# Own units every 7th of the stream, variances closed in groups, and the last unit of the partly kept batch loaded behind the 220th and kept on chip

## The chip, the cores and the metric

One Trainium2 chip. The program runs on all 8 cores at once, each with its own copy of the loop and its own share of the output; no core talks to another. Times are device microseconds (us) of the slowest core. A profile is one execution taken by the hardware profiler; its span goes from the first to the last instruction of a core. Engines are named as in the profile: PE is TensorE, PEld its weight load, DVE is VectorE, ACT ScalarE, POOL GpSimd, SP SyncE.

## What is computed

`x` is 16 x 64 x 256 x 256 float32. The output is `x` plus a 1x1 convolution of the group-normalised `x`, with the activations quantised by one scale for the whole tensor:

```python
def _act_quant(x):                      # x: the normalised tensor
    xc = jnp.clip(x, -8.0, 8.0)
    s = jnp.maximum(jnp.max(jnp.abs(xc)), EPS) / 127.0
    return jnp.clip(jnp.round(xc / s), -127.0, 127.0) * s
def _gn(v, G=32, eps=1e-5):             # mean and variance per image and pair of channels
    g = v.reshape(B_, G, C_ // G, H_, W_)
    ...
    return ((g - m) / jnp.sqrt(s + eps)).reshape(v.shape)
...
x = x + conv1x1(_act_quant(_gn(x)), _weight_quant(weight))   # weights to -1, 0, 1 times a scale
```

The scale needs the largest normalised value of all 16 images. So each core must read the whole tensor once for that maximum, and its own two images once more for the output, save what it keeps on chip.

## The kernel before

**Units.** A unit is 128 partitions x 2048 float32, 1.0486 MB (1,024 KB), one DMA. A core has 224 *stream* units, which are the 14 images of the other cores, and 2 x 16 *own* units, its two images. Own batch 0 is SPLIT (the partly kept one), own batch 1 is WHOLE (kept whole).

**Slots.** On-chip memory holds 27 slots of a unit. Slot 26 (`FOLD_SLOT`) is scratch during the stream, the other 26 are used in turn. An own unit that is kept (all 16 of WHOLE, and the last `KEPT` = 4 of SPLIT) takes its slot out of the turn, so the ring of slots in use for the stream shrinks from 26 to 6. Behind the stream the 12 units of SPLIT that were not kept are loaded again: seven *early* ones into the six ring slots and the fold slot, five *late* ones into slots of WHOLE once their output is stored.

**Order.** The list `items` is the order of loads and of work on every engine. Before, SPLIT's units 0 and 1 stand behind stream unit 16, the next behind 24, 32 and so on to 128 (`SPLIT_FROM`, `SPLIT_EVERY`); WHOLE's 0 and 1 behind 159, the next behind 163, 167 and so on to 215 (`WHOLE_FROM`, `WHOLE_EVERY`).

**Work of a stream unit**, in this order: SP loads it (L294), once the unit that held the slot before has been reduced (L286). POOL adds quarters of it pairwise into one of two fold buffers (L350), at most two units ahead of PE. PE sums these over the partitions of a group in 8 matmuls (L594). ACT sums the 256 columns to the mean (L397) and squares the unit in place about that mean with the sum of squares (L400). DVE takes the maximum of the squares (L509), which frees the slot.

**Work of an own unit**: POOL and PE as above, but the sums of a batch's units 0 and 1 add up in one PSUM bank (their mean becomes the shift, L381) and those of the others in another (L390). ACT squares about the shift into PSUM scratch (L372). DVE takes the maximum at once and owes the minimum, which it takes behind the next stream unit (both L525).

**Closings.** A variance is a small matmul over the sums of squares (L600, L602, L607) and a step of ACT (L364), then a reciprocal and a product on DVE (L493, L494). `SOON` is 218. DVE does the sums of both own batches behind unit 217 (`own_sums`, L459 to L471), their peaks behind 218 (`own_peaks`), the variances of the own batches behind 221 (L488) and those of the first 218 stream units with them behind 222 (L493 to L520). The last six stream units are closed at the end (L607). Then come the largest value over partitions (L531, L610, L536), the scales (to L547) and the output.

**Output.** 66 pieces (64 of 1024 columns and the first one in halves): ACT scales and rounds to int16 (L418), DVE clips (L553), PE multiplies (L620), DVE combines with `x` in the slot (L562), SP stores (L310). The order is WHOLE, the early units, the kept ones, the late ones. The late loads (L316) are issued between the stores, each two units behind the store that empties its slot.

SP works through one list in order, so its waits hold back all loads and stores behind them.

Of the kernel before, what the change touches and what calls it, by code (L numbers as in the profile page):

```python
# [51 lines left out]
def preact_quant_conv_kernel(nc, own, others, weight, out):  # L52
# [17 lines left out]
    SOON = N - CLOSED_LATE  # L70
    after = {}
    for t, first, every in ((SPLIT, SPLIT_FROM, SPLIT_EVERY), (WHOLE, WHOLE_FROM, WHOLE_EVERY)):
        for j in range(UNITS_OF):
            after.setdefault(first + max(j - 1, 0) * every, []).append(("own", t, j))
    items = []
    for n in range(N):
        items.append(("stream", n))
        items += after.get(n, [])
    at_item = {item: i for i, item in enumerate(items)}
    assert max(after) < SOON - 2 and SPLIT_FROM + (UNITS_OF - 2) * SPLIT_EVERY < WHOLE_FROM  # L80
# [9 lines left out]


# [51 lines left out]
    with ExitStack() as ctx:  # L143
# [36 lines left out]
        OWN = slice(0, OWN_BATCHES)  # L180
        COLS = OWN_BATCHES + N
        SOON_COLS = slice(OWN_BATCHES, OWN_BATCHES + SOON)
        LATE_COLS = slice(OWN_BATCHES + SOON, COLS)
        neg_means = stage1(COLS)
        square_sums = stage1(COLS)
        peaks = stage1(COLS + 1)
# [5 lines left out]
        neg_shift, neg_rest, own_max, own_min, shift_sq, std, recip_std = (stats(OWN_BATCHES) for _ in range(7))  # L192
        affine, act_affine = (stats(2 * OWN_BATCHES).rearrange("p (k t) -> p k t", k=2) for _ in range(2))
# [44 lines left out]
        rest_ready = sem("rest_ready")  # L238
        squared = sem("squared")
# [114 lines left out]
        def _(act):  # L354
# [20 lines left out]
            for i, item in enumerate(items):  # L375
                if item[0] == "own":
# [11 lines left out]
                    if j + 1 == UNITS_OF:  # L388
# [5 lines left out]
                col = slice(OWN_BATCHES + n, OWN_BATCHES + n + 1)  # L394
# [257 lines left out]
```

## Time and profile before

| | us |
|---|---|
| runs, median (lowest to highest) | 955.65 (955.27 to 957.35) |
| the profiled execution | 956.92 |
| its span, core 7, the slowest | 955.4 |
| spans of the other cores | 947.5 to 954.6 |
| mean granted TensorE clock of the cores | 0.913 to 0.926 |

The page cuts the span into 40 slices of 23.9 us: a digit is the busy share in tenths. The windows view gives the same for stretches of one's choice: for each engine busy microseconds and, in brackets, the count of instructions; then the granted clock of TensorE (PEclk), the mean busy share of the 16 DMA engines, and the GB/s that they moved. A timeline row is the start, the length (of a merged run of instructions, from the first to the last), the engine, the line, the operation, the tiles and shapes, the count, and in square brackets how long the engine had been idle and what released it. An SPq row covers a series of DMA issues, not the transfers.

### The profile page before, as it was taken

To read this page: it belongs to the slowest core of one execution; us is meant where nothing else is said; L and a number is where in the kernel's file an instruction comes from. 1 tells how busy PE (TensorE), PEld (TensorE's weight loads), DVE (VectorE), ACT (ScalarE), POOL (GpSimd) and SP (SyncE) were. 2 spreads that over 40 slices of the span, in tenths; PEclk is the share of its full clock that TensorE was granted. 3 is DMA by queue.
4 is the path that set the end of the run, shared out by engine and by line. 5 is a ranking of instruction groups with operands and counts; after the bars stand their busy time and mean duration, and the time that the engine had idled before them with its cause. 6 is when DMAs were issued, how large, how long until landed. Compare 5 with 4: busy or idle time off the path is not lost.

```text
span 955.4 us, 9594 instructions; the slowest of 8 cores (947.5 to 955.4 us)
## 1 busy us (share of the span) xinstructions
PE 638.3 (67%) x2185; PEld 365.5 (38%) x2185; DVE 756.3 (79%) x469; ACT 719.1 (75%) x1040; POOL 641.5 (67%) x527
## 2 busy tenths in 40 slices
PE   3767667767767676767676777667676677366660
PEld 2444444444444444444444444444444444100000
DVE  2878877787887787887777778989888889899990
ACT  2978777887878778778878877778787788588860
POOL 4877778787777877777878787778778778100000
PEclk9999999999999999999999999999999999655555
DMA  8999999999999999999999999999999998999998
GB/s 267 335 332 335 336 329 338 341 339 333 339 338 337 336 336 336 334 334 338 341 335 334 337 336 337 333 335 334 341 337 331 324 315 280 300 280 337 346 352 319
DMA packets 43989, 315.22 MB, mean 330 GB/s; under 512 B 5024, under 2 KB 5024, under 8 KB 6048
## 3 DMA queue, kind: packets, MB, share of 16 engines
q1 hardware_dynamic: 43776, 314.59, 98.3%
q14 instruction: 33, 0.27, 0.2%
q8 instruction: 20, 0.33, 0.1%
q10 hardware_dynamic: 160, 0.03, 0.0%
HBM read 281.05 MB, written 33.55 MB: 329 GB/s over the span
## 4 chain that ended last, share of the span: by engine, by line
DMA 34%; SPq 32%; DVE 14%; issue 7%; ACT 3%; PE 3%; POOL 3%; DVEq 0%; ACTq 0%; POOLq 0%
SPq L294 31%; DMA slots<-others 29%; DVE slots L562 7%; DMA slots<-own 6%; DVE levels L509 4%; POOL slots L350 3%; PE product L594 3%; ACT slots L400 2%; DVE levels L553 1%; ACT levels L418 1%; DVE stats L525 1%; ACT product L397 0%; PE product L620 0%; DVE stats L471 0%; DVE levels L493 0%
## 5 line engine op out<-in xcount | busy, mean ns | idle before, releaser
L350 POOL TENSOR_TENSOR slots<-slots 128x512 f32<-128x512 f32 x512 | 639.7, 1271 | 173.1 <-DMA slots<-others 131.8
L594 PE MATMUL product<-slots,levels 128*128 128x256 f32 x2048 | 571.0, 404 | 229.5 <-POOL slots L350 194.6
L509 DVE TENSOR_REDUCE levels<-slots 128x1 f32<-128x2048 f32 x224 | 508.6, 2283 | 159.6 <-ACT slots L400 158.5
L594 PEld LDWEIGHTS product<-slots,levels 128*128 128x128 f32 x2048 | 355.0, 192 | 445.1 <-issue 415.4
L400 ACT ACTIVATE slots<-slots,levels 128x2048 f32<-128x2048 f32 x224 | 448.5, 2002 | 21.3 <-ACT product L397 0.7
L397 ACT ACTIVATE product<-product 128x256 f32<-128x256 f32 x224 | 82.4, 368 | 150.1 <-PE product L594 148.2
L525 DVE TENSOR_REDUCE stats<-slots 128x1 f32<-128x2048 f32 x64 | 145.5, 2276 | 0.0
L418 ACT ACTIVATE levels<-slots,stats 128x1024 int16<-128x1024 f32 (+1 forms) x66 | 79.4, 1213 | 18.5 <-PE product L620 17.3
L620 PE MATMUL product<-levels,w_lhsT 128*128 128x512 bf16 x128 | 65.0, 608 | 37.4 <-DVE levels L553 37.3
L562 DVE SCALAR_TENSOR_TENSOR slots<-product,stats,slots 128x1024 f32<-128x1024 f32 (+1 forms) x66 | 82.1, 1244 | 1.3 <-PE product L620 0.9
L372 ACT ACTIVATE product<-slots,stats 128x2048 f32<-128x2048 f32 x32 | 62.5, 1954 | 0.5 <-ACT product L381 0.2
L620 PEld LDWEIGHTS product<-levels,w_lhsT 128*128 128x128 bf16 x128 | 8.9, 104 | 92.9 <-issue 92.9
L397 ACT ACTIVATION_READ_ACCUMULATOR product<-product 128x1 f32 x224 | 43.0, 192 | 0.0
L400 ACT ACTIVATION_READ_ACCUMULATOR slots<-slots,levels 128x1 f32 x224 | 41.8, 186 | 0.0
L553 DVE TENSOR_SCALAR levels<-levels 128x1024 bf16<-128x1024 int16 (+1 forms) x66 | 26.9, 407 | 1.3 <-ACT levels L418 1.3
L568 PE MATMUL product<-slots 128*128 128x128 bf16 x1 | 0.3, 266 | 14.6 <-DVE slots L447 14.6
L441 DVE TENSOR_REDUCE stats<-slots 128x1 f32<-128x64 f32 x1 | 0.2, 220 | 7.7 <-DMA slots<-weight 7.7
L381 ACT ACTIVATE product<-product 128x256 f32<-128x256 f32 x2 | 0.7, 369 | 7.2 <-PE product L594 7.2
L372 ACT ACTIVATION_READ_ACCUMULATOR product<-slots,stats 128x1 f32 x32 | 6.0, 186 | 0.0
L568 PEld LDWEIGHTS product<-slots 128*128 128x128 bf16 x1 | 0.1, 102 | 14.6 <-issue 14.6
L409 ACT ACTIVATE stats<-stats 128x1 f32<-128x1 f32 x1 | 0.2, 202 | 6.3 <-DVE stats L537 6.3
L607 PE MATMUL product<-levels 128*128 128x6 f32 x2 | 0.6, 355 | 5.6 <-ACT slots L400 5.6
(61 smaller groups left out, 21.3 us busy)
## 6 DMA issues: line engine op xcount, KB each, us to landing
slots<-others SPq DMA_DIRECT2D x224, 1024.0 KB, 34.0
slots<-own SPq DMA_DIRECT2D x44, 1024.0 KB, 33.1
out<-slots SPq DMA_DIRECT2D x28, 1024.0 KB, 25.2
out<-slots SPq DMA_DIRECT2D x8, 512.0 KB, 5.3
slots<-weight ACTq DMA_DIRECT2D x2, 16.0 KB, 8.6
```

The source lines that it names most:

```text
L294: sp.dma_start(held(item), source).then_inc(load_of(item)[0], 16)
L350: pool.tensor_tensor(folded[i % 2][:, to:to + ADDED], held(item)[:, a:a + ADDED], held(item)[:, b:b + ADDED], ALU.add).then_inc(pair_folde ...
L372: nc.scalar.activation(squares_junk, held(("own", t, j)), ACT.Square, bias=neg_shift[:, t:t + 1], accum_out=own_sq_sums[:, t, j:j + 1]).th ...
L397: nc.scalar.activation(parts_ps[n % 2], parts_ps[n % 2], ACT.Copy, accum_out=neg_means[:, col]).then_inc(mean_ready, 1)
L400: nc.scalar.activation(held(item), held(item), ACT.Square, bias=neg_means[:, col], accum_out=square_sums[:, col]).then_inc(squared, 1)
L418: nc.scalar.activation(levels_of(u), slots[:, slot_of[item], cols], ACT.Identity, bias=act_affine[:, 1, t:t + 1], scale=act_affine[:, 0, t ...
L509: nc.vector.tensor_reduce(peaks[:, OWN_BATCHES + n:OWN_BATCHES + n + 1], held(item), AX_X, ALU.max).then_inc(reduced, 1)
L525: nc.vector.tensor_reduce(to[:, t, j:j + 1], held(item), AX_X, op).then_inc(reduced, 1)
L553: nc.vector.tensor_scalar(levels_of(u, ints), levels_of(u), QMAX, -QMAX, ALU.min, ALU.max).then_inc(clipped, 1)
L562: nc.vector.scalar_tensor_tensor(part, product_of(u), out_scale[:, :], part, ALU.mult, ALU.add).then_inc(combined, 1)
L594: mm = pe.matmul(to, sums, folded[i % 2][:, at:at + FOLD], start=opens and at == 0, stop=closes and at + FOLD == PAIRS * ADDED)
L620: mm = pe.matmul(to[:, n:n + BANK], w_lhsT[:, :], of[:, n:n + BANK], start=True, stop=True)
```

## The change

`KEPT` goes from 4 to 5, so that eleven units of SPLIT are loaded again: six early and five late. The last unit of SPLIT (`LAST`) is not loaded with the others but behind stream unit 220, into a slot that then leaves the ring, which goes from 6 slots to 5.

SPLIT's units 0 and 1 stand behind stream unit 5, the next behind 12, 19 and so on to 96 (unit 14). WHOLE's 0 and 1 stand behind 110, the next behind 117 and so on to 194 (unit 13), then 203 and 209.

The variances are closed in four groups: stream units 0 to 149 (matmul behind unit 151, ACT at 152, DVE behind 153), 150 to 208 (behind 210, 211, 212), WHOLE (sums behind 211, peaks behind 212, matmul behind 213, ACT behind 214, DVE behind 215, the square root behind 216), and at the end stream units 209 to 223 with SPLIT. SPLIT's sums and peaks are both made behind unit 222, with the mean of `LAST` added from a PSUM bank of its own. The own columns move behind those of the stream, so that the last group lies together.

The core of the diff:

```diff
-KEPT = 4
+KEPT = 5
 FOLD_SLOT_TURN = 2
-CLOSED_LATE = 6
-SPLIT_EVERY = 8
-SPLIT_FROM = 16
-WHOLE_EVERY = 4
-WHOLE_FROM = 159
-STATS = 132
+OWN_EVERY = 7
+SPLIT_FROM = 5
+WHOLE_FROM = 110
+WHOLE_LAST = (203, 209)
+SPLIT_LAST = 220
+CLOSED = (150, 209)
+STATS = 133
...
-    SOON = N - CLOSED_LATE
...
+    own_after = {("own", t, j): first + max(j - 1, 0) * OWN_EVERY
+                 for t, first in ((SPLIT, SPLIT_FROM), (WHOLE, WHOLE_FROM)) for j in range(UNITS_OF)}
+    for k, n in enumerate(WHOLE_LAST):
+        own_after["own", WHOLE, UNITS_OF - len(WHOLE_LAST) + k] = n
+    LAST = ("own", SPLIT, UNITS_OF - 1)
+    own_after[LAST] = SPLIT_LAST
...
+        items += [item for item, at in own_after.items() if at == n]
...
+    whole_ended = own_after["own", WHOLE, UNITS_OF - 1] + 1
...
+    closings = [slice(0, CLOSED[0]), slice(CLOSED[0], CLOSED[1]), slice(N + WHOLE, N + WHOLE + 1),
+                slice(CLOSED[1], N + SPLIT + 1)]
+    product_after = {CLOSED[0] + 1: 0, CLOSED[1] + 1: 1, whole_ended + 3: 2}
...
+    own_squares_order = [item for item in squares if item[0] == "own"]
+    junk_used = dict(zip(own_squares_order[1:], own_squares_order))
+    rest_units = {SPLIT: UNITS_OF - 1, WHOLE: UNITS_OF}
...
-            def close_variances(n, at):
-                act.wait_ge(var_made, n)
+            def close_variances(k):
+                at = closings[k]
+                act.wait_ge(var_made, k + 1)
                 nc.scalar.activation(var_eps[:, at], var_ps[:, at], ACT.Identity,
                                      scale=-1.0, bias=eps[:, :]).then_inc(var_ready, 1)
+            def guess_std(t, n):
+                act.wait_ge(own_var_ready, n)
+                nc.scalar.activation(std[:, t:t + 1], var_eps[:, N + t:N + t + 1], ACT.Sqrt).then_inc(std_guessed, 1)
             def own_squares(t, j):
                 act.wait_ge(*load_of(("own", t, j)))
-                if t + j > 0:
-                    act.wait_ge(squared, squared_at[("own", t, j - 1) if j else ("own", t - 1, UNITS_OF - 1)])
+                if ("own", t, j) in junk_used:
+                    act.wait_ge(squared, squared_at[junk_used["own", t, j]])
                 nc.scalar.activation(squares_junk, held(("own", t, j)), ACT.Square, bias=neg_shift[:, t:t + 1],
...
+                    if item == LAST:
+                        act.wait_ge(item_summed, i + 1)
+                        nc.scalar.activation(own_first_ps, own_first_ps, ACT.Copy,
+                                             accum_out=neg_last).then_inc(last_ready, 1)
+                    elif j + 1 == rest_units[t]:
...
-                if n == SOON + 2:
-                    close_variances(1, slice(0, OWN_BATCHES + SOON))
-                if n == SOON + 4:
-                    act.wait_ge(own_var_ready, OWN_BATCHES)
-                    nc.scalar.activation(std[:, :], var_eps[:, OWN], ACT.Sqrt).then_inc(std_guessed, 1)
-            close_variances(2, LATE_COLS)
+                if n - 1 in product_after:
+                    close_variances(product_after[n - 1])
+                if n == whole_ended + 6:
+                    guess_std(WHOLE, 1)
+            close_variances(len(closings) - 1)
+            guess_std(SPLIT, 2)
...
+            def own_sums(t):
+                at, own_col = slice(t, t + 1), slice(N + t, N + t + 1)
+                dve.wait_ge(rest_ready, t + 1)
+                if t == SPLIT:
+                    dve.wait_ge(last_ready, 1)
+                    one(neg_rest[:, at], neg_rest[:, at], neg_last, None, ALU.add)
...
+            def over_variances(k):
+                at = closings[k]
+                dve.wait_ge(var_ready, k + 1)
+                if k >= 2:
+                    t = WHOLE if k == 2 else SPLIT
+                    col = var_eps[:, N + t:N + t + 1]
+                    nc.vector.tensor_scalar(col, col, shift_sq[:, t:t + 1], None, ALU.subtract).then_inc(own_var_ready, 1)
+                    dve.wait_ge(own_var_ready, k - 1)
                 then(nc.vector.reciprocal(recip_var[:, at], var_eps[:, at]))
-                then(nc.vector.tensor_tensor(peaks[:, at], peaks[:, at], recip_var[:, at], ALU.mult))
...
-                    if n == SOON - 1:
-                        own_sums()
-                    if n == SOON:
-                        own_peaks()
-                    if n == SOON + 3:
-                        own_variances()
-                    if n == SOON + 4:
-                        early_cols = slice(0, OWN_BATCHES + SOON)
-                        over_variances(early_cols)
-                        then(nc.vector.tensor_reduce(peaks[:, COLS:COLS + 1], peaks[:, early_cols], AX_X, ALU.max))
+                    nc.vector.tensor_reduce(peaks[:, n:n + 1], held(item), AX_X, ALU.max).then_inc(reduced, 1)
+                    if n in (whole_ended + 1, N - 2):
+                        own_sums(SPLIT if n == N - 2 else WHOLE)
+                    if n in (whole_ended + 2, N - 2):
+                        own_peaks(SPLIT if n == N - 2 else WHOLE)
+                    if n - 2 in product_after:
+                        k = product_after[n - 2]
+                        over_variances(k)
+                        if k < 2:
+                            to = COLS + k
+                            then(nc.vector.tensor_reduce(peaks[:, to:to + 1], peaks[:, closings[k]], AX_X, ALU.max))
...
+                    if item == LAST:
+                        to, opens, closes = own_first_ps, True, True
+                        pe.wait_ge(var_ready, 3)
+                    elif j + 1 == rest_units[t]:
+                        closes = True
...
-                if item == ("stream", SOON + 1):
-                    pe.wait_ge(own_sq_summed, 1)
-                    pe.matmul(var_ps[:, OWN], neg_mean_own, square_sums[:, OWN], start=True, stop=True)
-                    pe.wait_ge(squared, squared_at["stream", SOON - 1])
-                    pe.matmul(var_ps[:, SOON_COLS], neg_mean, square_sums[:, SOON_COLS],
+                if item[0] == "stream" and item[1] in product_after:
+                    k = product_after[item[1]]
+                    at = closings[k]
+                    if k < 2:
+                        pe.wait_ge(squared, squared_at["stream", at.stop - 1])
+                    else:
+                        pe.wait_ge(own_sq_summed, 1)
+                    if k > 0:
+                        pe.wait_ge(var_ready, k)
+                    pe.matmul(var_ps[:, at], neg_mean if k < 2 else neg_mean_own, square_sums[:, at],
                               start=True, stop=True).then_inc(var_made, 1)
-            pe.wait_ge(var_ready, 1)
+            pe.wait_ge(own_sq_summed, 2)
+            pe.wait_ge(last_ready, 1)
+            pe.matmul(var_ps[:, N + SPLIT:N + SPLIT + 1], neg_mean_own, square_sums[:, N + SPLIT:N + SPLIT + 1],
+                      start=True, stop=True)
             pe.wait_ge(squared, len(squares))
-            pe.matmul(var_ps[:, LATE_COLS], neg_mean, square_sums[:, LATE_COLS], start=True, stop=True).then_inc(var_made, 1)
+            pe.matmul(var_ps[:, CLOSED[1]:N], neg_mean, square_sums[:, CLOSED[1]:N],
+                      start=True, stop=True).then_inc(var_made, 1)
             pe.wait_ge(rows_maxed, 1)
             pe.matmul(row_ps, largest[:, :].broadcast_to([P, P]), ident, start=True, stop=True).then_inc(row_turned, 1)
```

## Rows read from the trace of the kernel before

**Rows 1.** The page: busy time, and the DMA share in tenths

```profile
PE 638.3 (67%) x2185; PEld 365.5 (38%) x2185; DVE 756.3 (79%) x469; ACT 719.1 (75%) x1040; POOL 641.5 (67%) x527
...
DMA  8999999999999999999999999999999998999998
```

**Rows 2.** Windows of core 7, the middle and the end of the stream

```profile
100.00:200.00 100.00, 69.79 (x254) 43.07 (x255) 79.81 (x36) 78.28 (x119) 79.27 (x65) 1.00 1.00 337
...
598.00:700.00 102.00, 71.89 (x263) 44.30 (x262) 88.36 (x41) 79.84 (x117) 80.81 (x65) 1.00 1.00 337
...
700.00:740.00 40.00, 27.58 (x102) 16.97 (x101) 33.27 (x16) 30.91 (x47) 32.07 (x26) 1.00 1.00 333
740.00:760.00 20.00, 13.48 (x51) 8.20 (x49) 16.41 (x9) 15.62 (x23) 15.27 (x13) 1.00 0.98 323
760.00:780.00 20.00, 14.52 (x53) 8.80 (x52) 18.56 (x9) 16.59 (x25) 16.25 (x14) 1.00 0.97 311
780.00:800.00 20.00, 15.46 (x57) 9.55 (x57) 16.74 (x8) 15.83 (x26) 17.83 (x16) 1.00 0.93 297
800.00:815.00 15.00, 11.63 (x46) 7.68 (x47) 13.80 (x23) 12.69 (x22) 12.68 (x11) 1.00 0.85 289
```

**Rows 3.** Timeline of SyncE, the last loads

```profile
776.20 0.33 SPq L294 DMA_DIRECT2D slots<-own  x1
778.40 28.89 SPq L294 DMA_DIRECT2D slots<-others  x8
810.64 16.70 SPq L298 DMA_DIRECT2D slots<-own  x7
```

**Rows 4.** Timeline of VectorE, the end of the stream

```profile
808.28 2.29 DVE L509 TENSOR_REDUCE levels<-slots 128x1 f32<-128x2048 f32 x1 [0.17 <-DVE stats L471]
...
821.98 1.52 DVE L493 RECIPROCAL levels<-levels 128x220 f32<-128x220 f32 x1
...
824.65 2.29 DVE L509 TENSOR_REDUCE levels<-slots 128x1 f32<-128x2048 f32 x1 [0.17 <-DVE levels L520]
...
828.04 0.16 DVE L500 TENSOR_TENSOR stats<-stats,levels 128x2 f32<-128x2 f32 x1
828.31 0.16 DVE L501 TENSOR_TENSOR stats<-stats 128x2 f32<-128x2 f32 x1
```

**Rows 5.** Timeline of GpSimd, the end of the stream

```profile
778.96 4.98 POOL L350 TENSOR_TENSOR slots<-slots 128x512 f32<-128x512 f32 x4 [1.42 <-PE product L594]
...
802.39 2.50 POOL L350 TENSOR_TENSOR slots<-slots 128x512 f32<-128x512 f32 x2 [1.35 <-PE product L594]
805.80 9.99 POOL L350 TENSOR_TENSOR slots<-slots 128x512 f32<-128x512 f32 x8 [0.91 <-DMA slots<-others]
```

**Rows 6.** Timeline of SyncE, the first stores

```profile
834.87 9.18 SPq L310 DMA_DIRECT2D out<-slots  x6
```

**Rows 7.** Windows of core 7, the output

```profile
835.00:955.40 120.40, 63.29 (x125) 8.56 (x125) 96.42 (x127) 75.53 (x62) 0.00 (x0) 0.50 0.97 327
```

**Rows 8.** Windows of core 4, up to its last landing

```profile
700.00:780.00 80.00, 55.14 (x201) 33.87 (x200) 67.11 (x31) 61.45 (x92) 63.55 (x51) 1.00 1.00 339
780.00:807.00 27.00, 20.87 (x81) 13.80 (x81) 25.15 (x28) 23.08 (x40) 23.87 (x21) 1.00 0.93 304
```

**Rows 9.** Window of core 3, up to its last landing

```profile
700.00:809.00 109.00, 80.10 (x297) 50.16 (x296) 95.14 (x59) 86.70 (x133) 90.76 (x74) 1.00 0.97 322
```

**Rows 10.** Timeline of VectorE, the unit that GpSimd began at 778.96

```profile
785.56 2.29 DVE L509 TENSOR_REDUCE levels<-slots 128x1 f32<-128x2048 f32 x1 [2.16 <-ACT slots L400]
```

**Rows 11.** The line of the loads, from 700 to 830 us

```profile
DMA to landing us min/median/max: 6.1/19.0/31.6
```

**Rows 12.** Window of core 7, the lowest rate of the stream

```profile
785.00:795.00 10.00, 6.79 (x25) 4.07 (x25) 9.44 (x5) 8.77 (x15) 8.46 (x8) 1.00 0.83 265
```

**Rows 13.** Waits, 740 to 830 us: who for whom, us, times, longest

```profile
ACT stats L406 <- DVE levels L488: 1.8, 1, 1.8
...
PE product L600 <- DVE levels L459: 1.0, 1, 1.0
```

More of the change, by code:

```diff
@@ L177, in preact_quant_conv_kernel @@
         folded = [fold_room(PAIRS * ADDED) for b in range(2)]
[L180 to L183, printed above, removed]
+        OWN = slice(N, N + OWN_BATCHES)
+        COLS = N + OWN_BATCHES
+        LATE_COLS = closings[-1]
         neg_means = stage1(COLS)
         square_sums = stage1(COLS)
-        peaks = stage1(COLS + 1)
+        peaks = stage1(COLS + 2)
         var_eps = stage1(COLS)
@@ L393, in _ @@
                 n = item[1]
-                col = slice(OWN_BATCHES + n, OWN_BATCHES + n + 1)
+                col = slice(n, n + 1)
                 act.wait_ge(item_summed, i + 1)
@@ L465, in each @@
-            def each(to, a, b, c, *ops):
-                for t in range(OWN_BATCHES):
-                    one = slice(t, t + 1)
-                    b_of, c_of = (x if x is None or isinstance(x, float) else x[:, one] for x in (b, c))
-                    steps[0] += 1
-                    nc.vector.tensor_scalar(to[:, one], a[:, one], b_of, c_of, *ops).then_inc(vec_step, 1)
-                dve.wait_ge(vec_step, steps[0])
-            def own_peaks():
-                dve.wait_ge(reduced, max(reduced_at["own", t, j] for t in range(OWN_BATCHES) for j in range(UNITS_OF)))
-                steps[0] += 1
-                nc.vector.tensor_reduce(own_max[:, :], own_maxs[:, :, :], AX_X, ALU.max).then_inc(vec_step, 1)
-                then(nc.vector.tensor_reduce(own_min[:, :], own_mins[:, :, :], AX_X, ALU.min))
-                each(own_max, own_max, neg_means, None, ALU.add)
-                each(own_min, own_min, -1.0, neg_means, ALU.mult, ALU.subtract)
-                each(own_max, own_max, own_min, None, ALU.max)
-                each(peaks, own_max, own_max, None, ALU.mult)
@@ L484, in own_variances, with one @@
-            def own_variances():
-                dve.wait_ge(var_ready, 1)
-                for t in range(OWN_BATCHES):
-                    nc.vector.tensor_scalar(var_eps[:, t:t + 1], var_eps[:, t:t + 1], shift_sq[:, t:t + 1], None,
-                                            ALU.subtract).then_inc(own_var_ready, 1)
-                dve.wait_ge(own_var_ready, OWN_BATCHES)
-            def over_variances(at):
+            def one(to, a, b, c, *ops):
+                then(nc.vector.tensor_scalar(to, a, b, c, *ops))
@@ new lines, in own_sums @@
+            def own_sums(t):
[4 more added lines that the diff above has]
+                    one(neg_rest[:, at], neg_rest[:, at], neg_last, None, ALU.add)
+                dve.wait_ge(squared, max(squared_at["own", t, j] for j in range(UNITS_OF)))
+                nc.vector.tensor_reduce(square_sums[:, own_col], own_sq_sums[:, t, :], AX_X,
+                                        ALU.add).then_inc(own_sq_summed, 1)
+                one(neg_means[:, own_col], neg_shift[:, at], 1.0 / FIRST_OF, neg_rest[:, at], ALU.mult, ALU.add)
+                one(shift_sq[:, at], neg_means[:, own_col], neg_shift[:, at], None, ALU.subtract)
+                one(shift_sq[:, at], shift_sq[:, at], shift_sq[:, at], None, ALU.mult)
@@ new lines, in own_peaks @@
+            def own_peaks(t):
+                at, own_col = slice(t, t + 1), slice(N + t, N + t + 1)
+                dve.wait_ge(reduced, max(reduced_at["own", t, j] for j in range(UNITS_OF)))
+                steps[0] += 1
+                nc.vector.tensor_reduce(own_max[:, at], own_maxs[:, t, :], AX_X, ALU.max).then_inc(vec_step, 1)
+                then(nc.vector.tensor_reduce(own_min[:, at], own_mins[:, t, :], AX_X, ALU.min))
+                one(own_max[:, at], own_max[:, at], neg_means[:, own_col], None, ALU.add)
+                one(own_min[:, at], own_min[:, at], -1.0, neg_means[:, own_col], ALU.mult, ALU.subtract)
+                one(own_max[:, at], own_max[:, at], own_min[:, at], None, ALU.max)
+                one(peaks[:, own_col], own_max[:, at], own_max[:, at], None, ALU.mult)
```

30 lines of the change are left out of this document (10 added, 20 removed).

## The prediction

> **What bounds the kernel now.** I read the page first, then windows of the end of the stream, then the timelines of SyncE, GpSimd and VectorE there, then a second and a third core. By the page the DMA engines are 0.9 busy or more in nearly every slice, while the busiest compute engine, VectorE, has 79% of the span [rows 1]. The kernel is a stream of 1 MB units at a steady 337 GB/s [rows 2], that is 1.0486 MB / 337 = 3.11 us a unit. So a change can win only (a) where the DMA engines are not fed, (b) in the serial stretch between the last streamed unit and the first store, or (c) in bytes.
>
> (a) From 740 us the rate of core 7 falls in steps, 323, 311, 297 and 289 GB/s [rows 2]. These are the steps in which the ring of free slots shrinks to 8, 7 and 6: each own unit of the whole batch keeps its slot, and SyncE issues the last of them at 776.2 us. The eight stream loads behind it then take 28.9 us to issue, as each waits for an old slot, and the first again-load leaves at 810.64 [rows 3], just when VectorE ends the reduce of unit 218 (808.28 + 2.29, [rows 4]).
> (b) The last unit has landed when GpSimd begins it, 805.80 + 3 x 2.5 = 813.3 us [rows 5]; the first store is issued at 834.87 [rows 6], 21.6 us later. VectorE hardly rests there: from 808.28 to 826.94, the end of the last reduce, pass 18.7 us with six reduces of 2.2 us, 13.2 in all. The other 5.4 us are small work, 2.67 of them the closing of 220 columns between the last two reduces (821.98 to 824.65) [rows 4].
> (c) From 835 us to the end the DMA share is 0.97; VectorE is busy 96 of these 120 us, and TensorE, its clock at 0.50, 63 us [rows 7]. The stores end the kernel.
>
> **Part 1, where the own units stand.** The split batch goes from every 8th stream unit (from 16) to every 7th (from 5); the whole batch from every 4th (159 to 215) to every 7th (110 to 194), then 203 and 209. The work is the same. An own unit costs VectorE two reduces, 4.4 us; with four stream units that is 6 x 2.2 = 13.2 of 5 x 3.11 = 15.6 us, with seven 9 x 2.2 = 19.8 of 24.9 us. Both fit, and where the ring is long nothing is gained: the DMA share is 1.00 and the rate 337 at 100 us and at 600 to 700 us, at either density [rows 2]. Where the ring is short, the spacing decides, since both reduces can stand in front of the one that frees a slot. Counted from the positions, the ring before has 8 slots for 5 items, 7 for 5, 6 for 8; after, 8 for 10 items, 7 for 7, 6 for 12 with the last own unit, 5 for the last three. Behind the last own unit six units are still in flight, as it is one of them.
>
> What the short ring cost before, against 337 GB/s: core 7 lost 4 x 40 us + (14 + 26 + 40) x 20 us + 48 x 13.1 us = 2390 us x GB/s, / 337 = 7.1 us [rows 2]. The same schedule on core 4 held 339 GB/s through rings of 8 and 7 and lost only 33 x 27 / 337 = 2.6 us up to its last landing at 807 us [rows 8]. Core 3, from the middle, lost 15 x 109 / 337 = 4.9 us [rows 9]. So the length of the ring is not all of it; what falls into it counts, bursts on VectorE and GpSimd waiting for TensorE (at 802.39, [rows 5]). In a loop of six slots a stream unit has 6 x 3.11 = 18.7 us. From GpSimd's start to the end of its reduce pass 8.8 us (778.96 to 785.56 + 2.2, [rows 5, 10]), which leaves 9.9 us for a landing that takes 6.1 us at the least [rows 11]: 3.8 us of slack. Pure stream fits, and the new order has ten such units there (210 to 219); an own unit takes 4.4 us of it, and comes less often now. I take it that every core comes to core 4's loss: -4.5 us for core 7, -2.3 for core 3. The slowest core after may be any, so I take the middle, **-3.4 us**. Bounds: all is won, -7.1; or the rate of the worst windows, 265 GB/s [rows 12], 21% under 337, holds over the 15 items at 6 and 5 slots (15 x 3.11 x 0.21 = 9.8), with 7.7% over seven items (1.7) and 4.2% over ten (1.3): 12.8 lost, not 7.1, **+5.7**.
>
> The Trainium skill (DMA: Bandwidth & Descriptors, section Anatomy of one DMA) fits a DMA at about 2.0 us plus its bytes at 436 GB/s, so by an estimate 4.4 us for 1 MB and 5.5 us of slack in that loop; by it a short ring would cost nothing between own units, as in the second case below. The shortest landing in this trace is 6.1 us [rows 11], so the trace does not agree, and its number goes.
>
> **Part 2, the closings.** The streamed variances up to 208 are closed in two groups (150 and 59 columns) and the whole batch's alone, all before unit 220. At 1.52 us for 220 columns [rows 4] the first costs VectorE about 1.0 + 0.8 us, the second 0.4 + 0.7; at 152 VectorE is idle a fifth of the time [rows 2], so the first is free; the others fall in the ten units of pure stream. New waits of TensorE: behind 210 for the square of 208 and the closing before, behind 213 for VectorE's own sums, and at the last own unit for a closing long made. Behind them stand the next unit's sums, then GpSimd, at most two units ahead. The nearest row, L600, waited 1.0 us [rows 13]; 0 to 1.0, absorbed by the slack. Moved into the end is the split batch's last unit: a Square (2.2 us of ScalarE's beat), two reduces, and sums and peaks, eleven small steps of 0.27 us [rows 4] less what overlaps, 2.8 us. They take the place of the 2.67 us between the last two reduces, and ScalarE's wait of 1.8 us for the variances (L406, [rows 13]) ahead of unit 223 goes. At the start of the stream unit 5 in place of 16 moves nothing that waits: all first 26 loads go to empty slots.
>
> The end, counted from the landing T of the last unit, with units 3.1 us apart: the reduce of 220 ends at T - 12.5 + 8.8 = T - 3.7, the own maximum at T - 1.5, 221 (its square ready at T + 0.3) at T + 2.5, the own minimum at T + 4.7, 222 at T + 6.9, sums and peaks at T + 9.7, 223 at T + 12.0. Before, it ended at 824.65 + 2.29 = 826.94, T + 13.6. Behind it come one subtract more (+0.27) and the same 7.9 us to the first store. **-1.3 us**, so 20.3 us from T to the store. If the last units land closer together VectorE runs through and ends at about T + 10.5: -3; if it is one reduce behind when 220 comes, +1.
>
> **Part 3, one unit fewer.** It saves a load of 3.1 us, but not where it seems. Up to T there are 256 loads in both kernels, and from the first store on 32 stores and 5 late loads in both. The load goes from the seven behind the stream (six now), which run beside the serial stretch. It is worth only what of the seven is left at the first store: from 835 us on core 7 moves 327 x 120.4 = 39.4 MB [rows 7] or 37.6 units, 37 of them issued after 834.87; 0.6 unit is 1.8 us. With six the engines run dry some 2 us before the first store, which costs nothing more, as the stores come piece by piece from VectorE. The first store then starts on empty engines; **-1.2 us**, bounds 0 and -1.9.
>
> **Sum.** -3.4 - 1.3 - 1.2 = -5.9 us on the profiled span of 955.4 gives 949.5. The profiled execution took 956.92 us, 1.5 more than its span and 1.3 more than the median of the runs, 955.65. On the median it is 955.65 - 5.9 = **949.8 us**; this case's own range is 946.5 to 952.5.
>
> **The rivals.**
> Second, the stream stays fully fed up to T: -7.1 - 1.3 - 1.9, 945.4 us. For it: core 4 kept 339 GB/s down to a ring of 7. Against: even core 4 lost at 6.
> Third, the saved load was hidden anyway and the longer short ring gives back what the spacing wins: -1.3 alone, 954.4 us, no change. For it: the count of part 3. Against: core 4's rate.
> Fourth, slower: the ring starves the stream. 32 items instead of 18 run at 8 slots or fewer; at the worst rates +5.7 - 1.3 = +4.4, 960.1 us. For it: the steps of core 7 follow the ring. It decides from a loss of 7.1 + 1.3 = 8.4 us on, when the last 100 us before T run under about 309 GB/s.
>
> **How the numbers follow.** Forecast 0.55, fully fed 0.20, hidden anyway 0.14, starved 0.11. A measurement of this kernel can tell some 0.2% from no change, here 953.7 to 957.6. Faster 0.76 (the first two, and a little of the third's spread), same 0.13, slower 0.11. The range takes in the first three, with the low bound of part 2 below the second: 944.0 to 956.5.
>
> **What would show it.** Part 1: 325 GB/s or more in the last 100 us before T on the slowest core; wrong if it stays near 310. Part 2: about 20.3 us from GpSimd's start on unit 223 to the first store, with the two own reduces and the small steps ahead of the last reduce. Part 3: about 119 us from the first store to the end, against 120.5, and a dip of the DMA share just ahead of that store. The prediction fails above all if the last own units or the closings hold back the reduces that free the slots of 216 to 218.

## The result: 0.3% slower, and where the time went

In 20 runs each, the changed kernel took 960.62 us (median; 958.67 to 963.77), the kernel before 958.11 (954.64 to 961.43). The ratio is **1.0031, 95% interval 1.0019 to 1.0042**: slower by some 3 us. Forecast was 949.8 against 955.65, 0.6% faster, so the sign was wrong.

The profiled execution took 958.67 us. The page of its slowest core, core 6, the answer to [rows 1]:

```profile
span 957.1 us, 9642 instructions; the slowest of 8 cores (948.9 to 957.1 us)
PE 640.2 (67%) x2189; PEld 368.4 (38%) x2189; DVE 760.4 (79%) x478; ACT 721.1 (75%) x1045; POOL 641.0 (67%) x527
...
DMA  8999999999999999999999999999999998899998
...
DMA packets 43846, 314.18 MB, mean 328 GB/s; under 512 B 5008, under 2 KB 5008, under 8 KB 6032
```

The unit was saved, 314.18 MB where the kernel before moved 315.22, but the span did not shrink. The windows of core 6 beside [rows 2] and [rows 7]:

```profile
100.00:200.00 100.00, 69.82 (x250) 43.18 (x250) 77.95 (x35) 77.39 (x117) 77.44 (x62) 0.98 1.00 337
...
700.00:740.00 40.00, 29.62 (x109) 18.20 (x108) 33.55 (x16) 32.94 (x51) 33.19 (x27) 1.00 0.98 330
740.00:760.00 20.00, 13.76 (x52) 8.59 (x51) 15.86 (x8) 15.29 (x23) 15.07 (x13) 1.00 0.98 320
760.00:780.00 20.00, 14.01 (x53) 8.78 (x52) 16.85 (x9) 16.71 (x30) 16.49 (x14) 1.00 0.98 299
780.00:800.00 20.00, 14.87 (x55) 9.18 (x55) 18.25 (x23) 16.03 (x27) 15.78 (x13) 0.98 0.84 273
...
835.00:957.10 122.10, 63.78 (x126) 8.68 (x126) 96.97 (x128) 76.31 (x62) 0.00 (x0) 0.50 0.96 319
```

The middle runs at 337 GB/s as before. The end of the stream does not: 320, 299 and 273 GB/s where [rows 2] has 323, 311 and 297. GpSimd shows how the last units arrive, beside [rows 5]:

```profile
784.78 10.01 POOL L365 TENSOR_TENSOR slots<-slots 128x512 f32<-128x512 f32 x8 [0.66 <-DMA slots<-others]
797.03 2.50 POOL L365 TENSOR_TENSOR slots<-slots 128x512 f32<-128x512 f32 x2 [2.24 <-DMA slots<-others]
801.41 2.50 POOL L365 TENSOR_TENSOR slots<-slots 128x512 f32<-128x512 f32 x2 [1.88 <-DMA slots<-others]
805.10 2.49 POOL L365 TENSOR_TENSOR slots<-slots 128x512 f32<-128x512 f32 x2 [1.18 <-DMA slots<-own]
808.39 2.50 POOL L365 TENSOR_TENSOR slots<-slots 128x512 f32<-128x512 f32 x2 [0.80 <-DMA slots<-others]
812.81 4.96 POOL L365 TENSOR_TENSOR slots<-slots 128x512 f32<-128x512 f32 x4 [1.92 <-DMA slots<-others]
```

It waits up to 2.2 us for a load, and the last unit begins at 812.81 + 2.48 = 815.3. What held these loads stands on VectorE some 10 us earlier:

```profile
779.58 2.28 DVE L533 TENSOR_REDUCE levels<-slots 128x1 f32<-128x2048 f32 x1
...
782.87 2.29 DVE L533 TENSOR_REDUCE levels<-slots 128x1 f32<-128x2048 f32 x1 [0.17 <-DVE stats L480]
...
786.76 0.53 DVE L514 RECIPROCAL levels<-levels 128x59 f32<-128x59 f32 x1 [0.17 <-DVE levels L480]
787.39 1.24 DVE L518 TENSOR_TENSOR levels<-levels 128x59 f32<-128x59 f32 x1
788.73 0.21 DVE L543 TENSOR_REDUCE levels<-levels 128x1 f32<-128x59 f32 x1
789.12 6.67 DVE L533 TENSOR_REDUCE levels<-slots 128x1 f32<-128x2048 f32 x3 [0.17 <-DVE levels L543]
```

These are the reduces of units 211, 212 and 213 to 215. (The small steps between them are not shown.) Behind 212 stand the peaks of the whole batch and the closing of 59 columns, 3.9 us without a reduce (785.16 to 789.12), just when own unit 15 has taken two reduces. Each of these reduces frees the slot that the load six units on waits for.

**Reading the stages.** The slowest core differs from run to run, so I compare means over the eight cores of one profiled execution: the start of GpSimd on the last unit (T), from T to the first store, and from there to the end. The columns "lost" are the stretch's length less its bytes at 337 GB/s ("lost to T" from 700 us on). The chips' own steady rates are 336 to 338 GB/s on A, 337 to 340 on B, D and E and 340 to 341 on C, so measured against its own rate "lost to T" would be some 0.6 us more on B, D and E and 1.2 us more on C. "Spans" is the mean of all cores' spans over all timed runs, less that of the kernel before on the same chip (for chip A there are too few such runs of the kernel before). Its standard error is 0.3 to 0.4 us; every "give or take" below, and every number in brackets behind a difference of spans, is one standard error, and a 95% interval is about twice as wide to each side. It is a finer scale than the ratio, but not the same thing: the time of the program is that of its slowest core, and only the ratio goes by that. The chips differ (medians of the kernel before 946.2 to 958.1 us), so T is compared only on one chip.

| kernel, chip | ratio (95%) | spans, us | T | T to store | store to end | lost to T | lost T to store | lost behind |
|---|---|---|---|---|---|---|---|---|
| before, A | | | 810.0 | 21.5 | 120.3 | 5.4 | 2.2 | 3.0 |
| changed, A | 1.0031 (1.0019 to 1.0042) | | 812.1 | 20.2 | 120.6 | 6.7 | 3.8 | 5.2 |
| e1 changed, KEPT 4, B | 1.0019 (1.0002 to 1.0037) | +1.7 | 805.1 | 20.3 | 120.6 | 4.1 | 2.1 | 3.8 |
| e2 changed, KEPT 6, B | 1.0058 (1.0038 to 1.0079) | +5.2 | 809.6 | 20.3 | 119.8 | 7.9 | 6.9 | 4.5 |
| e3 before, positions, B | 1.0007 (0.9993 to 1.0021) | -0.1 | 805.4 | 18.8 | 120.6 | 4.2 | 1.8 | 2.8 |
| e4 changed, CLOSED 195, B | 1.0005 (0.9991 to 1.0018) | +1.8 | 806.8 | 20.4 | 120.1 | 5.3 | 4.1 | 4.8 |
| e5 changed, C | 1.0032 (1.0016 to 1.0048) | +3.2 | 805.5 | 20.2 | 120.6 | 7.1 | 4.1 | 5.0 |
| e6 before, one execution, C | | | 799.0 | 21.0 | 119.2 | 2.6 | 1.7 | 2.8 |
| e7 changed, short reduces, C | 1.0009 (0.9992 to 1.0027) | +0.7 | 801.6 | 19.6 | 119.7 | 4.3 | 2.8 | 4.4 |
| e8 before, from 153, C | 0.9993 (0.9977 to 1.0009) | -0.4 | 800.7 | 18.8 | 120.4 | 3.8 | 1.2 | 2.8 |
| e9 before, KEPT 5, D | 0.9994 (0.9979 to 1.0010) | -0.5 | 805.1 | 18.6 | 120.2 | 5.8 | 1.6 | 4.2 |
| e10 dense, KEPT 5, D | 1.0014 (0.9997 to 1.0030) | +1.6 | 805.3 | 21.0 | 120.1 | 4.8 | 3.9 | 4.8 |
| e11 dense, KEPT 4, D | 0.9993 (0.9978 to 1.0007) | 0.0 | 803.8 | 21.0 | 120.4 | 3.5 | 1.6 | 4.4 |
| e12 dense, late unit at 214, D | 1.0030 (1.0014 to 1.0047) | +2.8 | 808.2 | 20.2 | 120.6 | 7.6 | 2.9 | 5.3 |
| e13 before, a load left out, E | 1.0004 (0.9988 to 1.0020) | +0.2 | 804.6 | 21.2 | 120.3 | 4.2 | 3.5 | 5.0 |
| e14 e11, a load left out, E | 1.0010 (0.9995 to 1.0024) | +0.4 | 803.1 | 21.1 | 120.0 | 3.0 | 4.2 | 4.7 |
| e15 before, from 153, KEPT 5, E | 1.0031 (1.0014 to 1.0048) | +1.5 | 806.6 | 19.0 | 119.5 | 7.0 | 1.4 | 3.7 |

The first two rows hold the answer in short. The changed kernel has its last unit 2.1 us later, wins 1.3 us to the first store, and has the same 120 us behind it. Of the DMA time it loses 1.3 us more up to T, 1.6 more up to the store and 2.2 more behind it: the last two together are the unit that it no longer loads (3.1 us), spent idle, and a little more. The three steps add up to 1.1 us in this pair of single executions, where the medians of all runs differ by 2.5 us: single executions scatter by that much, so the stages show where time went, and the runs how much.

### The profile page after: what moved, and what is told of

The parts are those of the page before. It is cut to its first block, busy times and chain, and to the rows that moved or that the text cites. A ratio compares the mean times of both kernels' runs of the same rounds, so it can differ in the third digit from the quotient of the medians.

```text
span 957.1 us, 9642 instructions; the slowest of 8 cores (948.9 to 957.1 us)
## 1 busy us (share of the span) xinstructions
PE 640.2 (67%) x2189; PEld 368.4 (38%) x2189; DVE 760.4 (79%) x478; ACT 721.1 (75%) x1045; POOL 641.0 (67%) x527
## 2 busy tenths in 40 slices
DMA packets 43846, 314.18 MB, mean 328 GB/s; under 512 B 5008, under 2 KB 5008, under 8 KB 6032
## 4 chain that ended last, share of the span: by engine, by line
SPq 40%; DMA 28%; DVE 13%; issue 6%; ACT 4%; PE 4%; POOL 2%; DVEq 0%; ACTq 0%; POOLq 0%
SPq L309 40%; DMA slots<-others 24%; DVE slots L584 7%; DVE levels L533 4%; DMA slots<-own 4%; PE product L621 3%; ACT slots L424 3%; POOL slots L365 2%; DVE levels L575 1%; PE product L658 1%; ACT product L421 1%; ACT levels L442 0%; DVE stats L548 0%; SPq L301 0%; DVE stats L480 0%
```

## The experiments

Theory A was that the count of slots in the ring sets the loss; theory B, that it is the bursts on VectorE, stretches of work between the reduces that free slots.

**e1 and e2, the count of slots in the changed kernel.**

```diff
-KEPT = 5
+KEPT = 4        # e2: KEPT = 6
```

> The changed kernel with KEPT back at 4: one slot more in the ring (7 from unit 209 to 220, 6 behind), and one load more behind the stream (7). Theory A, the short ring: a loop of six slots lands units slower than the DMA engines could, so a seventh slot brings the last landing forward by 2 to 3 us, and the seventh load costs nothing as it runs beside the serial stretch: 957.5 to 958.5 us where the changed kernel has 960.6, so about equal to the kernel before or up to 0.1% faster. Theory B, bursts on VectorE set the loss and not the count of slots: landing unchanged, and the seventh load costs 0 to 1.8 us at the end: 960.6 to 962.5. If the saved load was worth its full 3.1 us, 963.7 without it.

> The changed kernel with KEPT at 6: one more unit stays on chip, the ring has 5 slots from 209 to 220 and 4 behind, five loads behind the stream. Theory A: the loop of five slots (15.6 us at 3.11 us a unit, against 8.8 us of work and at least 6 us of landing) is past its limit; the last landing comes 3 to 6 us later, 964 to 967 us, though 1 MB less is moved. Theory B: no change but for a load saved, 959 to 960.6.

With 4, 5 and 6 units kept the ratio rises, 1.0019, 1.0032 (e5), 1.0058, although each step loads 1 MB less. The spans go +1.7, +3.2, +5.2. That is A's direction, at half to three quarters of the size it said for e1 (1.5 us less than the changed kernel, where it said 2 to 3) and less than it said for e2 (2.0 us more, where it said 3 to 6). With six kept, the loss from T to the store is 6.9 us, as only five loads are left to cover it. Core 0 of e2:

```profile
780.00:812.00 32.00, 20.44 (x69) 13.64 (x68) 23.03 (x18) 22.98 (x38) 21.03 (x18) 0.89 0.90 296
812.00:835.00 23.00, 8.03 (x24) 4.92 (x24) 16.62 (x40) 10.60 (x17) 3.08 (x3) 0.65 0.54 198
```

The DMA engines are busy 0.54 of the stretch behind the stream. In the kernel before, with seven loads, core 7 has 0.95 from T to the first store:

```profile
813.30:834.87 21.57, 6.42 (x20) 3.35 (x19) 18.02 (x31) 11.42 (x18) 2.49 (x3) 0.66 0.95 302
```

**e3, the positions alone**, put into the kernel before:

```diff
-SPLIT_EVERY = 8
-SPLIT_FROM = 16
-WHOLE_EVERY = 4
-WHOLE_FROM = 159
+SPLIT_EVERY = 7
+SPLIT_FROM = 5
+WHOLE_EVERY = 7
+WHOLE_FROM = 110
+WHOLE_LAST = (203, 209)      # the last two of the whole batch
```

> The kernel before with the positions of the own units alone changed: the split batch every 7th from 5 (all 16, the last at 103), the whole batch every 7th from 110, then 203 and 209. KEPT 4, closings as before. The ring is at 9 to 7 slots for 23 items instead of 15, at 6 for 14 instead of 8. Theory A: the longer short ring costs 2 to 4 us in the landing of the last unit, ratio to before 1.002 to 1.004. Theory B: the own units are spread out, so fewer bursts, 0 to 3 us gained, ratio 0.997 to 1.000.

No change: 1.0007, spans -0.1. A's loss of 2 to 4 us is not there, and of B's 0 to 3 us of gain only the 0. But T to the store fell to 18.8 us from 21.0 to 21.5, as no own unit is left in the last 14. I had read T as the start of the serial stretch. It is not quite that: in the kernel before VectorE is behind its units at the end ([rows 4], six reduces and 5.4 us of small work without a rest), so the first store hangs on VectorE's queue, and a later T costs nothing until it catches up.

**e4, the closing moved out of the burst**, in the changed kernel:

```diff
-CLOSED = (150, 209)
+CLOSED = (150, 195)
```

> The changed kernel with CLOSED = (150, 195): the second closing goes from behind unit 212 to behind 198, out of the stretch with own sums and peaks; the last group grows from 16 to 30 columns. Theory A: little, 0 to -0.5 us (960.1 to 960.6), as the slots are what lacks. Theory B: the burst of small steps at unit 212 (5 us on VectorE) was what starved the loads; without 2.4 us of it the landing comes 1.5 to 2.5 us sooner, 958 to 959 us.

1.0005 where the changed kernel has 1.0032 (e5), spans +1.8 against +3.2: the closing at 212 costs 1.4 us (give or take 0.5) on the mean of the cores, and some 2.5 us by the ratios of the slowest core. That is B's part. In core 5 of e4 the same place reads

```profile
779.15 2.29 DVE L533 TENSOR_REDUCE levels<-slots 128x1 f32<-128x2048 f32 x1 [0.17 <-DVE stats L480]
...
783.04 6.82 DVE L533 TENSOR_REDUCE levels<-slots 128x1 f32<-128x2048 f32 x3 [0.17 <-DVE levels L480]
```

1.6 us from reduce to reduce, not 3.9. A wait for a load is still there (3.34 us on GpSimd at 794.31), but the loss up to T is 5.3 us on the mean, not 7.1.

**e5 and e6, the two kernels beside each other on chip C.**

> The changed kernel as it is, beside the others on one chip. Theory A (the count of slots): it stands at 1.002 to 1.004 of the kernel before, above the same kernel with KEPT 4 (1.0019). Theory B (the burst of small steps at unit 212): it stands above the one with CLOSED at 195 (1.0005) by at least 0.15%, and its last landing is 1.5 us or more later than that one's.

> One look at the kernel before on the chip of the other runs, for the landing of the last unit on all eight cores. Both theories: the landing of the last unit, mean of the cores, 2 us or more ahead of the changed kernel's; from there to the first store 21.5 us, then 120.3 us to the end.

The result repeats, 1.0032. T is 6.5 us later in this pair of executions and 2.1 in the first; single executions of the kernel before differ by some us, and the 3.2 us of the spans lie between.

**e7, the own reduces near the end cut short** in the changed kernel. They go over 64 of 2048 columns, so the maximum leaves out the rest of these units:

```diff
+seen = held(item)[:, 0:64] if at_item[item] >= at_item["own", WHOLE, UNITS_OF - 3] else held(item)
-nc.vector.tensor_reduce(to[:, t, j:j + 1], held(item), AX_X, op).then_inc(reduced, 1)
+nc.vector.tensor_reduce(to[:, t, j:j + 1], seen, AX_X, op).then_inc(reduced, 1)
```

> The changed kernel with the maxima and minima of the last three own units of the whole batch and of the late unit of the split batch taken over 64 columns, so that part of the maximum is left out: eight reduces of 2.2 us become short ones. Slots as in the changed kernel. Theory A: the ring is what lacks; the landing of the last unit comes 0 to 1 us earlier, and the end of VectorE's work only where it had been late, so 0 to -2 us in all (ratio 1.001 to 1.003). Theory B: with these bursts gone the landing comes 3 us or more earlier, ratio 0.996 to 0.999.

Spans +0.7 instead of +3.2: eight reduces of 2.2 us became ones of 0.2, some 16 us of VectorE, and that is worth 2.4 us (0.5). So work on VectorE between the last thirty units costs time, at about a seventh of its length. In this pair of single executions T is 3.9 us earlier and the stretch from T to the store 0.6 us shorter. The size lies between the two theories: with the slots unchanged most of the loss goes, and yet nothing is gained on the kernel before.

**e8, the last own unit six units earlier**, in the kernel before:

```diff
-WHOLE_FROM = 159
+WHOLE_FROM = 153
```

> The kernel before with WHOLE_FROM at 153 and nothing else: still every 4th, the last own unit behind 209 instead of 215. The ring has 6 slots for 14 units, not 8, but is not short earlier than in the kernel before by more than six units. The positions alone (own units every 7th) had their last landing later and the stretch from there to the first store 18.8 us, not 21.5. Theory A: the shorter stretch comes from the free end of the stream and stays here (18.8 us), the landing is later by 1 us or less: ratio 0.997 to 0.999. Theory B: the dense own units cost as before and the ring of six is harmless: landing unchanged, ratio 0.997.

T to the store is 18.8 us as expected, but the landing gives 1.8 us back, and the ratio is 0.9993: no change.

**e9, the saved unit alone**, in the kernel before:

```diff
-KEPT = 4
+KEPT = 5
```

> The kernel before with KEPT at 5 and nothing else: 1 MB less is loaded, 6 loads instead of 7 behind the stream, a ring of 5 slots behind unit 215. Theory that the saved load was hidden: the DMA engines lose its 3.1 us again between the last landing and the first 25 us of stores (the changed kernel lost 1.6 to 2.4 us more there in each of the two stretches than the kernel before), and the ring of five costs 1 to 3 us in the landing: ratio 1.001 to 1.004. If the saved load counts, 0.997 to 0.999.

0.9994, spans -0.5 (0.3): no change. Of what was expected, a ratio of 1.001 to 1.004 or of 0.997 to 0.999, neither came. The ring of five, here for the last eight units, loses 5.8 us up to T, and behind the first store 4.2 us are lost.

**e10 to e12, the changed kernel with two suspects taken out**, the ring that grows short from unit 110 on and the closing at 212, and two variants:

```diff
-WHOLE_FROM = 110
-WHOLE_LAST = (203, 209)
-CLOSED = (150, 209)
+WHOLE_EVERY = 4
+WHOLE_FROM = 153
+WHOLE_LAST = (205, 209)
+CLOSED = (140, 195)
+KEPT = 4                     # e11 only
...
+WHOLE_FROM = 147             # e12 only, with CLOSED (135, 193)
+WHOLE_LAST = (199, 203)
+SPLIT_LAST = 214
```

> The changed kernel with the whole batch every 4th from 153 to 209 (ring long until 153, short only from about 197) and CLOSED at (140, 195). If the early shortening of the ring and the burst of small steps at 212 are the two causes of the later landing, both are gone: DMA loss from 700 us to the last landing 4 us or less, where the changed kernel has 7.1 and this one with the closing alone moved 5.3; ratio 0.998 to 1.000. If positions do not matter, 1.0005 as with the closing alone moved.

> The same with KEPT back at 4, so 7 loads behind the stream and a ring of 7 slots until 220, 6 behind. Slots: landing 1 us earlier than with KEPT 5. The load: hidden, so the stretches behind the landing lose 3 us less, which cancels its 3.1 us. Expected equal to the KEPT 5 version within 0.1%, or ahead by up to 0.15%: 0.997 to 0.999. If a saved load counts in full, behind it by 0.2 to 0.3%.

> KEPT 5 with everything six units earlier: the whole batch every 4th from 147 to 203, the late unit of the split batch behind 214, CLOSED (135, 193). Nine units of pure stream end the stream, in a ring of five. The stretch from the last landing to the first store should fall from 20.3 to about 19.3 us, since the two own reduces no longer stand in the last ten units. If the count of slots matters (A), the ring of five costs more than that, landing 2 us later than with 220: ratio 1.000 to 1.003. If bursts alone matter (B), 0.997 to 0.999.

e10 stands at +1.6 us, as e4 (+1.8): a long ring until 153 instead of one that shrinks from 110 on is worth 0.2 us, nothing. Its loss up to T, 4.8 us, stayed above the 4 us it should have come down to. e11, the same with one slot and one load more, stands at 0.0, 1.6 us (0.4) ahead of e10 on the same chip and more than was expected (up to 0.15%, 1.4 us); e1 and e5 differ by 1.5. e12 came out as A said, +2.8 and 1.0030: its ring has five slots for nine units instead of three, its T is 2.9 us later than that of e10, and the stretch from T to the store, 20.2 us, did not fall to 19.3.

**e13 and e14, the load alone.** One of the loads behind the stream is not issued, so that part of the output is made from what lies in its slot; every slot stays:

```diff
+left_out = early[3]
+fill_of[left_out] -= 16
...
-    sp.dma_start(held(item), own[SPLIT, item[1]]).then_inc(load_of(item)[0], 16)
+    if item != left_out:
+        sp.dma_start(held(item), own[SPLIT, item[1]]).then_inc(load_of(item)[0], 16)
```

> The kernel before without the fourth of the seven loads behind the stream: this unit's output is made from what lies in its slot, a part of the result left out. Slots, positions and closings as before. If the saved load was hidden beside the serial stretch, no change within 0.1% (ratio 0.999 to 1.000). By the prediction's own count, -1.2 us, 0.9987. If it counts in full, -3.1 us, 0.9967.

> The kernel of e11 (KEPT 4, whole batch every 4th from 153, CLOSED 140 and 195, late unit behind 220) without the fourth load behind the stream, a part of the result left out: six loads as with KEPT 5 (e10), but the slots of KEPT 4. e11 stood at 0.9993, e10 at 1.0014. If the lost slot is what costs, this stands with e11 or below it, 0.997 to 0.9993, and the slot's price is the rest up to e10, 2 us or more. If six loads by themselves make the stretch behind the stream lose time, it stands near e10, 1.001.

**A load less is worth nothing**: +0.2 us in the kernel before, +0.4 against 0.0 in e11, each give or take 0.4. It turns into idle DMA time at once, 3.5 us lost from T to the store and 5.0 behind it, where the kernel before has 1.7 to 2.2 and 2.8 to 3.0. The windows of e13, core 2, from the first store at 829.31 on:

```profile
829.31:834.31 5.00, 2.81 (x7) 0.51 (x7) 4.27 (x8) 4.93 (x5) 0.00 (x0) 0.50 0.62 211
834.31:854.31 20.00, 13.31 (x27) 1.77 (x26) 20.00 (x27) 15.67 (x13) 0.00 (x0) 0.50 1.02 307
```

and the first five microseconds behind the first store in the kernel before (core 7) and in the changed kernel (core 6):

```profile
834.87:839.87 5.00, 2.80 (x7) 0.52 (x7) 4.27 (x8) 4.93 (x5) 0.00 (x0) 0.50 0.82 339
```

```profile
835.60:840.60 5.00, 3.08 (x8) 0.51 (x7) 4.59 (x8) 4.96 (x5) 0.00 (x0) 0.50 0.67 229
```

The 0.6 unit that I had counted as left over at the first store is there: (339 - 211) GB/s x 5 us = 0.64 MB. Without it the engines stand idle until VectorE has made enough stores, and the end does not move: 120.3 us behind the first store in both. So e10 less e14, both with six loads, is the price of the slot: 1.2 us (0.5). That is the weakest of these numbers. Its 95% interval reaches from 0.1 to 2.3 us, and by the ratios of the slowest core e14 (1.0010) stands with e10 (1.0014), not with e11 (0.9993), so e14 did not do what a pure price of the slot would have made of it (0.997 to 0.9993). What is firm is the two together, one slot fewer and one load fewer, 1.6 us (0.4).

**e15, e8 and e9 together.**

```diff
-KEPT = 4
-WHOLE_FROM = 159
+KEPT = 5
+WHOLE_FROM = 153
```

> The kernel before with WHOLE_FROM 153 and KEPT 5: both of the single changes that came out a little below the kernel before (0.9993 and 0.9994). If the saved load counts once the stretch from landing to store is 18.8 us, the two add up or do better: 0.996 to 0.998. If 15 units in a ring of five slots starve the stream, 1.000 to 1.003.

1.0031: two harmless changes make a harmful one. The spans say +1.5 (0.3), the ratio of the slowest core 3 us. The ring of five lasts 14 units instead of 8, and 7.0 us are lost up to T. On core 2 GpSimd waited for the loads

```profile
779.74 2.50 POOL L350 TENSOR_TENSOR slots<-slots 128x512 f32<-128x512 f32 x2 [3.03 <-DMA slots<-others]
...
802.10 4.95 POOL L350 TENSOR_TENSOR slots<-slots 128x512 f32<-128x512 f32 x4 [2.51 <-DMA slots<-others]
```

None of the variants beats the kernel before: the three at 0.9993 and 0.9994 have intervals that hold 1.

## Why the prediction was wrong

**The frame held.** The steady stream is untouched, all the difference lies at the end of the stream and in the bytes behind it, and the output takes the same time.

**Part 1, the positions: -3.4 us forecast; alone they brought nothing, and the changed kernel lost more up to T, not less.** The step that failed is "I take it that every core comes to core 4's loss". It rested on spacing, and the positions alone did nothing (e3 -0.1; e10 against e4, 0.2). Core 4's rate in the kernel before was one core in one execution, not a state that an order could hold. The mean of all cores had a loss of 5.4 us, which the changed kernel made 6.7. The slack of 3.8 us in the ring came from the shortest landing, 6.1 us. The stream loads issued from 780 to 812 us in the kernel before took 8.5 to 10.7 us at the median of a core, in part because they wait behind one another; against the 9.9 us left for a landing that is hardly any slack, and this is why small work on VectorE showed at once. Nor is the stretch where I used it, 210 to 219, pure stream: the minimum of own unit 15, the whole batch's sums and peaks and the closing lie in it. The landing of 4.4 us that the prediction set beside it is by a fit which the Trainium skill (DMA: Bandwidth & Descriptors, Anatomy of one DMA) gives for DMAs issued by GpSimd, while SyncE issues these loads.

**Part 2, the closings: the term was right, its cover was not.** T to the first store went from 21.5 to 20.2 us, the forecast -1.3, on the chip of the prediction. But "the others fall in the ten units of pure stream" took their cost as nothing, and there the closing of 59 columns at unit 212 costs 1.4 us (e4). I priced it at 1.1 us of VectorE; it took 2.2 on core 6, and stood behind 1.6 us of peaks. The -1.3 itself is partly no gain: where the last own unit is moved away T to the store falls to 18.8 us and the kernel is no faster (e3, e8), since T comes later.

**Part 3, the load: -1.2 us forecast, 0 measured** (e13, +0.2 give or take 0.4). The count was right, the load was hidden but for 0.6 unit, but the step "worth what is left at the first store" took the output as bound by its bytes from the first store on. It is not in its first microseconds: there the stores come at VectorE's pace, the engines run at 211 GB/s, and the 0.6 unit falls into that hole.

**What was not in the sum** is a price of the slot: 1.2 us by e10 and e14, with the doubt said there. With KEPT at 5 the ring has 6 slots for twelve units and 5 for the last three; with KEPT at 4 it has 7 and 6. I had held that six units in flight are enough. The late own unit, with its two reduces and its sums, is not the reason by itself: e11 has it too, and stands at 0.0.

Put together for the changed kernel: the closing 1.4, the slot together with the load that brings nothing 1.5 to 1.6 (e1 against e5, e10 against e11), the positions about 0: 3.0 of the 3.2 us measured. The four kernels cross-check: with both causes +3.2 (e5), without the closing +1.8 (e4), without the missing slot +1.7 (e1), with neither 0.0 (e11). By the ratios of the slowest core the same four read 3.0, 0.5, 1.8 and -0.7 us, so the closing is 2.5 and the slot with its load 1.2: the same two causes, with other shares. They were measured on three chips, each against the kernel before on its own. Of the rivals, "hidden anyway" had the load right. "Starved", at 0.11, had the direction; its size was 4.4 us against 3.2, and what was to decide for it showed on the slowest core, though not on the mean of the cores. The last 100 us before T, core 6 of the changed kernel and core 7 of the kernel before:

```profile
715.30:815.30 100.00, 71.34 (x253) 44.31 (x252) 82.36 (x52) 80.00 (x125) 77.41 (x64) 0.97 0.95 307
```

```profile
713.30:813.30 100.00, 72.12 (x265) 44.70 (x264) 85.67 (x56) 79.54 (x122) 81.65 (x67) 1.00 0.95 311
```

That is 307 GB/s, where part 1 wanted 325 or more and the starved ring less than about 309. From 700 us to T core 6 lost 8.9 us, past the 8.4 that were to decide it; the mean of the cores lost 6.7 and 7.1. The middle value of part 1 had been taken from the best core.

What stays open: how T and the stretch behind it trade in the kernel before, where e3, e8 and e9 shift 2 to 3 us from one to the other and end alike. That VectorE's backlog absorbs it was read from the rows, not tried alone. How the 1.6 us of slot and load divide between the two is also open, as the mean of the cores and the slowest core disagree on it.

## What to carry to other kernels

Bytes saved count only where the engines that move them set the end: find the hole that a transfer fills before pricing its removal, and test it by leaving the transfer out while every buffer stays. In a ring of buffers near its limit, small serial work ahead of the instruction that frees a buffer costs real time, and work is best put where the ring is still long. Take the slack of such a ring from the landings that are usual in it, not from the shortest. The best core of one execution shows what can happen, not what an order of work will bring to all of them.

## What the runs showed of the hardware

A two-input product on VectorE waits for GpSimd. The product of 59 columns (L518) took from 0.22 to 1.31 us on the eight cores of one execution of the changed kernel, while that of 220 columns in the kernel before, behind GpSimd's last work, took 0.39. Core 3, where GpSimd stood idle from 787.29 to 788.15, and core 6, where it was in the middle of a run of instructions of 1.25 us each:

```profile
787.45 0.22 DVE L518 TENSOR_TENSOR levels<-levels 128x59 f32<-128x59 f32 x1
```

```profile
787.39 1.24 DVE L518 TENSOR_TENSOR levels<-levels 128x59 f32<-128x59 f32 x1
```

The Trainium skill (GPSIMD Engine Reference, Specifications) says that the two engines share their SBUF interfaces and contend in instructions with two SBUF inputs; the trace agrees, and here the wait ends with GpSimd's instruction: on the six cores where GpSimd was at work when the product began, the product ended about 0.1 us or less behind the end of the GpSimd instruction then running.

The chips differ by more than all that was studied: the same kernel before had medians of 946.2, 949.7, 950.0, 950.3 and 958.1 us, and the steady stream ran at 340 to 341 GB/s on the first of these and 336 to 338 on the last.
